# Retention attention between two MoE layers: TensorE's loop written out, the queries' low halves made by POOL and spread by transfers, three score banks masked by DVE and one by POOL

### What does this kernel compute?

```python
def _L0_attn_ref(x, Wq, bq, Wk, bk, Wv, bv, Wo, bo, gamma):
    B, L, D = x.shape                      # 8, 1024, 256
    H, hd = (16, 16)
    q = (x @ Wq.T + bq).reshape(B, L, H, hd).transpose(0, 2, 1, 3)
    k = (x @ Wk.T + bk).reshape(B, L, H, hd).transpose(0, 2, 1, 3)
    v = (x @ Wv.T + bv).reshape(B, L, H, hd).transpose(0, 2, 1, 3)
    decay = gamma[None, :, None, None] ** idx[None, None, :, None]
    scores = jnp.einsum('bhqd,bhkd->bhqk', q, k)
    scores = scores * causal[None, None] * decay
    out = jnp.einsum('bhqk,bhkd->bhqd', scores, v)
    return out.transpose(0, 2, 1, 3).reshape(B, L, D) @ Wo.T + bo

x = x + 0.5 * ffn(layernorm(x))
x = x + attn(layernorm(x))
x = x + 0.5 * ffn(layernorm(x))
```

### What does the change do?

TensorE's loop over the batch rows becomes a Python loop, so that its instructions are written out 8 times; the other engines keep theirs. ACT writes a plain high half of the queries (one copy for two activations), POOL subtracts to get the low half, and SyncE's transfers (8 for each half block, 16 partitions each) spread both halves into the two zero-filled copies that the matmuls read. Of the four score banks DVE now masks 0, 2 and 1, in that order, and ACT copies and POOL masks only bank 3. The first block keeps the old way. The diff:

```diff
--- before.py
+++ after.py
@@ -835,7 +835,7 @@
         xth, xtl = several(2, "xth", [P, KD, BLK], F32R), several(2, "xtl", [P, KD, BLK], F32R)
         xt3, lt = sb("xt3", [P, KD, BLK]), sb("lt", [P, P])
         qt, kt = several(2, "qt", [P, KD, BLK]), several(2, "kt", [P, KD, BLK])
-
+        q2 = sb("q2", [P, 2, KD, BLK], F32R)
         qx = several(2, "qx", [P, 2, KD, 2, BLK], F32R)
         kh, kl = several(2, "kh", [P, KD, BLK], F32R), several(2, "kl", [P, KD, BLK], F32R)
         ss = several(2, "ss", [P, NSUB, KD, 2, CH])
@@ -853,7 +853,7 @@
         ps_st = ps("ps_st", [P, KD, PAIR])
 
         b_in, zeroed, chain = sem("b_in"), sem("zeroed"), sem("chain")
-        x_in, xr_in, x2_out = ([sem(f"{n}{i}") for i in range(2)] for n in ("x_in", "xr_in", "x2_out"))
+        x_in, xr_in, x2_out, qx_in = ([sem(f"{n}{i}") for i in range(2)] for n in ("x_in", "xr_in", "x2_out", "qx_in"))
         ve2, sd2_ready, rs2_ready, xn_ready = sem("ve2"), sem("sd2_s"), sem("rs2_s"), sem("xn_s")
         x_turned, xth_ready, xtl_ready = sem("x_turned"), sem("xth_s"), sem("xtl_s")
         q_done, q_taken, qh_ready, ql_ready = sem("q_done"), sem("q_taken"), sem("qh_s"), sem("ql_s")
@@ -890,7 +890,11 @@
             def load_residual(b, s):
                 sp.dma_start(xr[s][:], xv[b]).then_inc(xr_in[s], 16)
 
-
+            def expand_queries(b, s, k):
+                sp.wait_ge(ql_ready, 2 * b + k + 1)
+                for h in range(HH):
+                    rows = slice(h * HD, (h + 1) * HD)
+                    sp.dma_start(qx[s][rows, :, k, h % 2, :].bitcast(F32), q2[rows, :, k].bitcast(F32)).then_inc(qx_in[s], 16)
 
             def slot(r, j):
                 q, b, s, t = place(r, j)
@@ -900,6 +904,8 @@
                     sp.dma_start(ov[b - 1], x2[1 - s][:]).then_inc(x2_out[1 - s], 16)
                     sp.dma_start(tv[b - 1], x2[1 - s][:]).then_inc(x2_out[1 - s], 16)
                     load_residual(b + 1, 1 - s)
+                if t in (1, 2):
+                    expand_queries(b + 1, 1 - s, t - 1)
                 if t == 3:
                     sp.wait_ge(xn_ready, 2 * b + 6)
                     load_x(b + 4, s)
@@ -916,7 +922,7 @@
             for b in range(2):
                 sp.wait_ge(xn_ready, 2 * (b + 1))
                 load_x(b + 2, b)
-
+            sp.wait_ge(zeroed, 2)
             with sp.Fori(0, B) as r:
                 for j in range(1, NR + 1):
                     slot(r, j)
@@ -925,7 +931,8 @@
                 sp.wait_ge(x_in[s], 16 * (B + 2))
             sp.wait_ge(xr_in[0], 16 * (B + 1))
             sp.wait_ge(xr_in[1], 16 * (B + 1))
-
+            sp.wait_ge(qx_in[0], 16 * HH * KD * B)
+            sp.wait_ge(qx_in[1], 16 * HH * KD * B)
 
         @block.gpsimd
         def _(pool):
@@ -939,21 +946,25 @@
                 nc.gpsimd.tensor_tensor(kl[s][:, k, :], kt[s][:, k, :], kh[s][:, k, :].bitcast(F32),
                                         ALU.subtract).then_inc(kl_ready, 1)
 
+            def low_queries(b, s, k):
+                pool.wait_ge(qh_ready, 2 * b + k + 1)
+                nc.gpsimd.tensor_tensor(q2[:, 1, k], qt[s][:, k], q2[:, 0, k].bitcast(F32), ALU.subtract).then_inc(ql_ready, 1)
+
             def masked_scores(q, p):
-                for i, g in enumerate((2, 3)):
-                    pool.wait_ge(ss_act, 2 * q + i + 1)
-                    heads = ss[p][:, g].rearrange("p k e i -> p (k e) i")
-                    nc.gpsimd.tensor_tensor(heads, heads, c["causal"][:].unsqueeze(1).to_broadcast([P, 2 * KD, CH]),
-                                            ALU.mult).then_inc(masked, 1)
+                pool.wait_ge(ss_act, q + 1)
+                heads = ss[p][:, 3].rearrange("p k e i -> p (k e) i")
+                nc.gpsimd.tensor_tensor(heads, heads, c["causal"][:].unsqueeze(1).to_broadcast([P, 2 * KD, CH]),
+                                        ALU.mult).then_inc(masked, 1)
 
             def slot(r, j):
                 q, b, s, t = place(r, j)
                 masked_scores(q, j % 2)
                 if t == 1:
                     add_bias(1 - s, turns(r, j // TPB + 1))
+                if t in (1, 2):
+                    low_queries(b + 1, 1 - s, t - 1)
                 if t in (2, 3):
                     low_keys(b + 1, 1 - s, t - 2)
-
 
             for i in range(NV):
                 last = nc.gpsimd.memset(vx[i][:], 0.0)
@@ -962,11 +973,11 @@
             nc.gpsimd.memset(xt3[:, :, 0:2 * P], 0.0).then_inc(xt3_ready, 1)
             for s in range(2):
                 pool.sem_inc(x2_out[s], 32)
-
+            nc.gpsimd.memset(qx[1][:].bitcast(F32), 0.0).then_inc(zeroed, 1)
             pool.wait_ge(b_in, 16 * 4)
-            add_bias(0, 1)
             for k in range(KD):
                 low_keys(0, 0, k)
+            add_bias(0, 1)
             masked_scores(0, 0)
             with pool.Fori(0, B) as r:
                 for j in range(1, NR + 1):
@@ -992,10 +1003,7 @@
 
             def high_queries(b, s, k):
                 act.wait_ge(q_taken, 2 * b + k + 1)
-                for odd in range(2):
-                    last = nc.scalar.activation(qx[s][:, 0, k, odd, :], qt[s][:, k, :], ACT.Copy,
-                                                scale=c["pair_mask"][:, odd * HD:odd * HD + 1])
-                last.then_inc(qh_ready, 1)
+                nc.scalar.copy(q2[:, 0, k], qt[s][:, k]).then_inc(qh_ready, 1)
 
             def keys(b, s, k):
 
@@ -1007,8 +1015,7 @@
 
             def scores(q, p):
                 act.wait_ge(s_done, q + 1)
-                for g in (2, 3):
-                    nc.scalar.copy(ss[p][:, g].rearrange("p k e i -> p (k e i)"), ps_w[g][:]).then_inc(ss_act, 1)
+                nc.scalar.copy(ss[p][:, 3].rearrange("p k e i -> p (k e i)"), ps_w[3][:]).then_inc(ss_act, 1)
 
             def heads(q, p):
                 act.wait_ge(o_done, q + 1)
@@ -1065,7 +1072,11 @@
             for half in range(2):
                 normalised(1, 1, half)
             for k in range(KD):
-                high_queries(0, 0, k)
+                act.wait_ge(q_taken, k + 1)
+                for odd in range(2):
+                    last = nc.scalar.activation(qx[0][:, 0, k, odd, :], qt[0][:, k, :], ACT.Copy,
+                                                scale=c["pair_mask"][:, odd * HD:odd * HD + 1])
+                last.then_inc(qh_ready, 1)
             for k in range(KD):
                 keys(0, 0, k)
             for half in range(2):
@@ -1115,13 +1126,7 @@
                                                c["decay"][:, k, s * BLK:(s + 1) * BLK],
                                                ALU.add, ALU.mult).then_inc(q_taken, 1)
 
-            def low_queries(b, s, k):
-                dve.wait_ge(qh_ready, 2 * b + k + 1)
-                for odd in range(2):
-                    last = nc.vector.scalar_tensor_tensor(qx[s][:, 1, k, odd, :], qt[s][:, k, :],
-                                                          c["pair_mask"][:, odd * HD:odd * HD + 1],
-                                                          qx[s][:, 0, k, odd, :].bitcast(F32), ALU.mult, ALU.subtract)
-                last.then_inc(ql_ready, 1)
+
 
             def values(q, v):
                 dve.wait_ge(v_done, q + 1)
@@ -1131,7 +1136,7 @@
 
             def scores(q, p):
                 dve.wait_ge(s_done, q + 1)
-                for g in range(2):
+                for g in (0, 2, 1):
                     nc.vector.tensor_tensor(ss[p][:, g].rearrange("p k e i -> p (k e) i"),
                                             ps_w[g][:].rearrange("p (h i) -> p h i", h=2 * KD),
                                             c["causal"][:].unsqueeze(1).to_broadcast([P, 2 * KD, CH]),
@@ -1168,8 +1173,6 @@
             def slot(ch, r, j, first=False):
                 q, b, s, t = place(r, j)
                 scores(q, j % 2)
-                if t in (1, 2):
-                    low_queries(b + 1, 1 - s, t - 1)
                 if j <= NR - 1 and not first:
                     running_state(r, j - 1)
                 if t >= 2:
@@ -1201,7 +1204,12 @@
             for k in range(KD):
                 queries(0, 0, k)
             for k in range(KD):
-                low_queries(0, 0, k)
+                dve.wait_ge(qh_ready, k + 1)
+                for odd in range(2):
+                    last = nc.vector.scalar_tensor_tensor(qx[0][:, 1, k, odd, :], qt[0][:, k, :],
+                                                          c["pair_mask"][:, odd * HD:odd * HD + 1],
+                                                          qx[0][:, 0, k, odd, :].bitcast(F32), ALU.mult, ALU.subtract)
+                last.then_inc(ql_ready, 1)
             for half in range(2):
                 turned(1, 1, half)
             statistics_in(0, 2)
@@ -1257,10 +1265,14 @@
                 q, b, s, t = place(r, j)
                 pe.wait_ge(vx_ready, q + 1)
                 if not first:
-                    pe.wait_ge(ss_act, 2 * q)
+                    pe.wait_ge(ss_dve, 3 * q)
```

(25 more changed lines are left out.)

### Where does the old version spend its time?

One profiled execution on the slowest core, in us unless ns is written; L12 is line 12 of the kernel. 1 busy time (PEld: TensorE's weight loads), 2 busy tenths in 40 slices (PEclk: granted clock), 3 DMA queues, 4 the chain that ended last, 5 costly groups with the idle time before them and its releaser, 6 DMA issues. The chain is left out here.

```text
span 2296.2 us, 46463 instructions
## 1 busy us (share of the span) xinstructions
PE 2055.6 (90%) x17715; PEld 1791.8 (78%) x17715; DVE 1451.9 (63%) x3107; ACT 853.8 (37%) x1685; POOL 1211.7 (53%) x1057
## 2 busy tenths in 40 slices
PE   5379999999999994888888988459999999999997
PEld 4269999989998994677777777249999899899896
DVE  6846565665656654667777777855665655656655
ACT  4423332332323322545445544432332333323332
POOL 5176666666666664455455555244545444445444
PEclk9789999999999997899999999789999999999998
DMA  7622332323333334112222122332424333333233
GB/s 257 136 68 47 80 80 47 82 46 83 81 46 83 80 48 80 44 52 75 66 75 75 49 75 66 76 66 40 84 44 83 83 46 83 71 58 78 49 78 44
DMA packets 142710, 166.68 MB, mean 73 GB/s; under 512 B 32624, under 2 KB 129136, under 8 KB 142448
## 3 DMA queue, kind: packets, MB, share of 16 engines
q0 software_dynamic: 54272, 70.08, 18.8%
q1 hardware_dynamic: 87360, 84.55, 12.9%
q10 hardware_dynamic: 976, 10.50, 1.4%
HBM read 114.36 MB, written 61.21 MB: 76 GB/s over the span
## 5 line engine op out<-in xcount | busy, mean ns | idle before, releaser
L669 ACT ACTIVATE f_gelu<-f_ps_up 128x512 f32<-128x512 f32 x514 | 307.3, 598 | 973.8 <-PE f_ps_up L72 973.8
L714 DVE CAST f_gh<-f_gelu 128x512 fp32r<-128x512 f32 x514 | 242.1, 471 | 570.3 <-ACT f_gelu L669 567.4
L70 PE MATMUL f_ps_out<-f_wdh,f_gh 128*128 128x256 f32 x2048 | 575.1, 281 | 4.9 <-DVE f_gl L65 4.7
L71 PE MATMUL f_ps_out<-f_wdh,f_gl 128*128 128x256 f32 x2048 | 572.3, 279 | 0.0
L72 PE MATMUL f_ps_out<-f_wdl,f_gh 128*128 128x256 f32 x2048 | 570.9, 279 | 0.0
L70 PE MATMUL f_ps_up<-f_xh,f_wgh 128*128 128x512 f32 x1028 | 413.0, 402 | 5.6 <-DVE f_xl L65 5.6
L70 PEld LDWEIGHTS f_ps_out<-f_wdh,f_gh 128*128 128x128 f32 x2048 | 385.8, 188 | 34.7 <-DVE f_gl L65 12.7
L71 PE MATMUL f_ps_up<-f_xh,f_wgl 128*128 128x512 f32 x1028 | 407.6, 397 | 0.0
L72 PE MATMUL f_ps_up<-f_xl,f_wgh 128*128 128x512 f32 x1028 | 407.5, 396 | 0.0
L71 PEld LDWEIGHTS f_ps_out<-f_wdh,f_gl 128*128 128x128 f32 x2048 | 384.9, 188 | 22.9
L72 PEld LDWEIGHTS f_ps_out<-f_wdl,f_gh 128*128 128x128 f32 x2048 | 385.4, 188 | 0.0
(11 more groups left out here) (232 smaller groups left out, 3217.1 us busy)
## 6 DMA issues: line engine op xcount, KB each, us to landing
f_wg_raw<-in_w_gate SPq DMA_DIRECT2D x18, 1024.0 KB, 4.9
f_wd_raw<-in_w_down SPq DMA_DIRECT2D x18, 1024.0 KB, 8.7
a_xb<-after_moe SPq DMA_DIRECT2D x20, 512.0 KB, 3.8
a_xr<-after_moe SPq DMA_DIRECT2D x18, 512.0 KB, 5.9
r_x<-in_x SPq DMA_DIRECT2D x16, 512.0 KB, 9.3
out_rows<-a_x SPq DMA_DIRECT2D x16, 512.0 KB, 3.0
dispatch_rows<-a_x SPq DMA_DIRECT2D x16, 512.0 KB, 5.0
f_xg<-in_x,f_idx_row POOLq DMA_INDIRECT x128, 2.8
```

Of the source, the lines that this page charges most:

```text
L70: nc.tensor.matmul(out, ah, bh, start=first, stop=False)
L71: nc.tensor.matmul(out, al, bh, start=False, stop=False)
L669: nc.scalar.activation(g[s][:], ps_up[s][:], ACT.Gelu).then_inc(g_ready, 1)
L714: nc.vector.tensor_copy(gh[s][:], g[s][:]).then_inc(gh_ready, 1)
```

### How fast was the old version?

| what | value |
|---|---|
| time, median of 3 | 2293.46 us |
| the profiled execution's time | 2298.2 us |
| its span in the profile | 2296.2 us |
| PE busy | 2055.6 us (90%) |
| PE weight loads busy | 1791.8 us (78%) |
| DVE busy | 1451.9 us (63%) |
| ACT busy | 853.8 us (37%) |
| POOL busy | 1211.7 us (53%) |

### What happened to the run time?

Run time went up by 1.0%.

The changed kernel took 2316.29 us (median of 4 runs, 2315.53 to 2320.69) against 2293.68 us for the kernel before (4 runs): 22.6 us more, ratio 1.010 with a 95% interval of 1.0083 to 1.0118. It is slower, where 50 us less was forecast. The profiled execution has a span of 2313.6 us, 17.4 us above that of before.

The account below looks back on a forecast made before the run. The matmul engine was taken to set the attention's pace; 56 to 59 us from its loop turns plus perhaps 3 us of relief, less 8 to 12 us, gave about 50 us less: 2243 us, range 2225 to 2272 us.

Parts of the forecast that it names:

- The term for the written-out loop: Attention, matmul engine's loop turns: 34.6 us of stops and 21 to 24 us of slow clock go, 56 to 59 us.
- 8 to 12 us off: Attention: other engines' own turns and transfers due before each block's first scores take 8 to 12 us from the gain.
- The danger: Attention: spreading transfers wait behind POOL's work, holding the matmul engine 4 us or more in 15 blocks; 2305 us; slower 0.08.
- The relief of the other engines: Attention: DVE freer by about 0.85 us a slot, shortening the matmul engine's waits before the output projection by perhaps 3 us.

### Why was the prediction wrong?

**Where the time went.** The main cause of the slower kernel is the place of the queries' low half on POOL: it was put behind the bias addition, which waits for the residual's load, so the 16 transfers that spread the queries begin 12.1 us into the slot t = 1 and land after TensorE wants them. TensorE waits 43.9 us for them, in 15 blocks, and its clock falls behind 14 of these waits. With these two steps of POOL exchanged and nothing else, the kernel took 2243.61 us in place of 2316.29, and the wait fell to 2.2 us: the order is shown to be the cause.

**The ledger.** From windows of 10 us over the attention, from its first score matmul to its last output projection, I added up the time in which no matmul ran, and the clock not granted (one minus the granted clock, times the length):

| kernel | attention, us | no matmul | clock not granted |
|---|---|---|---|
| before | 513.8 | 56.8 | 30.8 |
| changed | 528.3 | 66.0 | 42.2 |
| changed, POOL's steps exchanged | 459.5 | 24.7 | 3.4 |
| before, loop written out | 461.5 | 26.1 | 3.2 |
| changed, loop kept | 525.6 | 65.7 | 35.2 |

(Clock that is low while nothing runs costs nothing, so the two columns overlap.) Between the changed kernel and the one with POOL's steps exchanged lie 68.8 us of attention: 41.3 us of it is idle time, as much as the wait for the queries fell (41.7 us), and 27.5 us is left for work that ran at the lower clock (38.8 us of clock not granted, part of it while nothing ran). The wait itself is six tenths of the loss, the clock that goes with it four.

**The term for the written-out loop was right, and a little high.** 56 to 59 us were forecast from the stops after the turn (34.6 us in seven) and their clock (21 to 24 us). With the loop written out alone the kernel took 47.3 us less, and its attention in the profile 52.3 us less (the profiled execution of the kernel before took 4.5 us more than its median). 30.7 us of that is idle time, since other short waits grew a little, and the 21.6 us left is about what the lower clock had cost. The forecast read the stops as fetching of instructions after the jump. That fits, since they went with the jump and straight code ran without them, but no row of a trace names what they are. The Trainium skill describes such a stop in "Runtime: NRT & Kernel Launch", section "Instruction fetch mechanics": a taken branch to a target outside the window of pages held makes the engine wait for a fetch, and prefetch is sequential. No run here shows the size of that window.

**The term that failed** was the one for what stands against the gain, "8 to 12 us off" for the other engines' turns and the transfers. It was about 70 us: 2316.29 us less the 2246.55 us of the loop written out alone, nearly all of it the wait and its clock (68.8 us above). It was never summed from rows, although they were there. These are of the kernel before, in one block (start, us, engine, line, what, idle before):

```profile
1098.15 0.39 PE L1273 MATMUL a_ps_w<-a_qx,a_kh 32*128 32x256 f32 x4 [0.27 <-DVE a_qt L1114]
1098.60 0.40 SPq L900 DMA_DIRECT2D out_rows<-a_x  x1
1099.18 0.40 SPq L901 DMA_DIRECT2D dispatch_rows<-a_x  x1
1099.80 0.85 SPq L891 DMA_DIRECT2D a_xr<-after_moe  x1
...
1105.62 2.40 POOL L934 TENSOR_TENSOR a_xr<-a_xr,a_bo_r 128x1024 f32<-128x1024 f32 x1 [2.31 <-DMA a_xr<-after_moe]
...
1119.92 0.39 PE L1273 MATMUL a_ps_w<-a_qx,a_kh 32*128 32x256 f32 x4
```

The slot t = 1 begins at 1098.15. The bias addition begins 7.5 us into it and takes 2.4 us, the low half adds 1.3 (as POOL's subtraction for the keys does), and TensorE wants the spread queries 21.8 us into it, at 1119.92. That leaves 10.6 us for 16 transfers and the landing of the last. Transfers (of 512 KB here) leave the queue 0.6 us apart in these rows, so the sixteenth would be issued 9 us after the first, and the quickest kind of transfer in the trace of before lands in 2.3 us at the median: 11.3 us by this estimate, more than there is. In the changed kernel they took 13.2 us, at 0.71 us each and 2.4 us of landing.

**The danger was named, and its chance was put too low.** The forecast told of the transfers waiting behind POOL's bias and mask work, holding TensorE for 4 us or more in each of 15 blocks with the clock falling behind it, and gave 2305 us for that case; the time was 2316.29. That is in the main what happened. The wait was 2.9 us a block and not 4, and what held POOL was less its work than its wait for the residual's load: 5.5 us of idle time before the addition in the block shown, against 2.4 us for the addition. The exchange of the two steps took both out of the way, so they were not timed apart. The case had a chance of 0.08, with no sum of the chain behind that chance.

**The relief of the other engines was worth little.** Up to 3 us were forecast from it. With the loop written out, the new split of the masks changed 2246.55 into 2246.64 us. All of the change with POOL's order mended gave 2243.61 us, 2.9 us less than the loop written out alone. The four runs of each don't overlap (2241.53 to 2243.97 and 2245.51 to 2248.17), while the intervals of their ratios to the kernel before do, so a gain of 3 us is likely and not proven. The windows from 1000 to 1200 us of these two, first the loop written out alone, then the changed kernel with POOL's order mended (us, busy of PE, PEld, DVE, ACT, POOL, clock, DMA share, GB/s):

```profile
1000.00:1200.00 200.00, 188.70 (x3204) 153.90 (x3196) 160.15 (x365) 114.49 (x248) 114.92 (x78) 1.00 0.26 78
```

```profile
1000.00:1200.00 200.00, 190.01 (x3173) 155.89 (x3171) 139.91 (x362) 92.57 (x204) 87.15 (x63) 1.00 0.50 116
```

DVE, ACT and POOL have 20 to 28 us less to do, and TensorE has its 189 or 190 of 200 in both: it sets the pace.

**Why two gains and losses did not add.** With the loop kept and the rest changed, the kernel took 2311.85 us, so in that company writing out the loop brought nothing (2316.29). The time won at the turn was spent in the wait for the transfers, whose landing is set by POOL and SyncE and not by how soon TensorE arrives: with the loop kept TensorE stood 28.3 us at the turns and 17.2 us for the transfers, with it written out 43.9 us for the transfers.

### What carries over to other kernels?

A step that moves to another engine takes its place in that engine's order, and inherits every wait ahead of it: put work that the critical engine needs ahead of work that waits for a load. Before adding transfers, sum the chain from the first input to the landing (waits of the making engine, issue times number, landing) against the time at which the result is wanted. If a change holds two parts, time them one at a time; here one part was worth 47 us and the order of two lines in the other cost 73.

### What did the runs show of the hardware that was not expected?

- Work on POOL lengthens work on DVE. The operation for the low halves of the queries (128 x 512, two inputs from SBUF), from the view of the instructions that write its tile, first in the kernel before and then with the loop written out and the new masks (count, duration in ns min/median/max, first and last start):

```profile
L1121 DVE SCALAR_TENSOR_TENSOR a_qx<-a_qt,pair_mask,a_qx x64: 739/1760/1833, 944.0 to 1430.7; 128x512 fp32r<-128x512 f32 x64
```

```profile
L1119 DVE SCALAR_TENSOR_TENSOR a_qx<-a_qt,pair_mask,a_qx x64: 741/830/2872, 942.7 to 1379.9; 128x512 fp32r<-128x512 f32 x64
```

  The operation and its data are the same. Its median fell from 1.76 to 0.83 us when POOL masked one bank beside it and not two; with the loop written out alone, and two banks on POOL, it stayed at 1.76 us, so the loop is not the reason. One block of the run with the new masks shows it within one kernel (rows of DVE and of POOL):

```profile
1113.46 1.28 POOL L945 TENSOR_TENSOR a_ss<-a_ss,causal 128x512 f32<-128x512 f32 x1 [3.64 <-ACT a_ss L1009]
1115.34 1.40 DVE L1119 SCALAR_TENSOR_TENSOR a_qx<-a_qt,pair_mask,a_qx 128x512 fp32r<-128x512 f32 x2
...
1121.29 1.27 POOL L945 TENSOR_TENSOR a_ss<-a_ss,causal 128x512 f32<-128x512 f32 x1
1121.88 2.93 DVE L1119 SCALAR_TENSOR_TENSOR a_qx<-a_qt,pair_mask,a_qx 128x512 fp32r<-128x512 f32 x2
1122.52 1.74 POOL L939 TENSOR_TENSOR a_kl<-a_kt,a_kh 128x512 fp32r<-128x512 f32 x1
```

  Two operations took 1.40 us while POOL stood idle, and 2.93 us beside its work; POOL's own subtraction took 1.74 us there and 1.28 us elsewhere. The masks on DVE, with one input from PSUM, stayed at 0.68 us in both. The Trainium skill has this in "GPSIMD Engine Reference", section "Key points": POOL shares its way to SBUF with the vector engine, and they contend when that engine has two SBUF inputs. The two rows agree with it. DVE's waits don't show the cost, only the duration of the operation does.
- A short stop can be enough for the clock to fall, and its length does not tell whether or when it will. In the changed kernel the four score matmuls after stops of 1.55 and 2.17 us took 0.58 and 0.59 us (half clock). After a stop of 2.83 us they took 0.39 us (full clock), and the granted clock fell to 0.50 one microsecond later and stayed there for 3 us. After a stop of 2.43 us it stayed at 1.00 through that slot and the next. What decides between them stays open. Four of these rows of its matmul engine's timeline:

```profile
994.53 0.39 PE L1285 MATMUL a_ps_w<-a_qx,a_kh 32*128 32x256 f32 x4 [2.83 <-DMA a_qx<-a_q]
...
1060.39 0.59 PE L1285 MATMUL a_ps_w<-a_qx,a_kh 32*128 32x256 f32 x4 [2.17 <-DMA a_qx<-a_q]
...
1259.87 0.39 PE L1285 MATMUL a_ps_w<-a_qx,a_kh 32*128 32x256 f32 x4 [2.43 <-DMA a_qx<-a_q]
...
1388.25 0.58 PE L1285 MATMUL a_ps_w<-a_qx,a_kh 32*128 32x256 f32 x4 [1.55 <-DMA a_qx<-a_q]
```

- A transfer of 64 KB from SBUF to SBUF over 16 partitions costs the issuing queue 0.71 us from one to the next, with the queue doing nothing else, and lands 2.4 us after its issue (median). "DMA: Bandwidth & Descriptors" in the Trainium skill, section "Anatomy of one DMA", gives about 2.0 us of fixed cost for a transfer issued from GpSimd; the 2.4 us here, on another kind of queue, are near it. The 0.71 us is what sixteen of them multiply.
